# First tile pair of a three-layer transformer step handled one tile at a time, with zero products on TensorE before the tokens come

## What was changed

The first pair of x is loaded as two transfers of one tile, with the identity between them; the iota table comes after the ffn weights and has its own semaphore. Tile 0 and tile 1 each have their own variance, root, normalization, transposes and splits, in a new order on ScalarE and VectorE; the root of pair 1 comes after them. GpSimd writes zeros into a part of a buffer that is not in use yet, and TensorE multiplies these 16 times before the first transposes and 4 times between the transposes of the two tiles, into a bank that holds nothing then. In the parts left out of the diff, the semaphores and the counts of later roots are moved by one.

```diff
--- before.py
+++ after.py
@@ -220,11 +220,15 @@
         y_ps = [ps[:, 0:512], ps[:, 512:1024]]
         ge_ps, ht_ps = ps[:, GE * W:(GE + 1) * W], ps[:, HT * W:(HT + 1) * W]
         xt_ps, xt2_ps = ps[:, 2048:3072], ps[:, 3072:3584]
+        zeros = swap[:, 0, 0:P]
         ring_ps = ps[:, RING * W:(RING + 1) * W]
         xt_first = [xt_ps, ps[:, 1024:2048]]
 
-        first_in, const_in = sem("first_in"), sem("const_in")
-        x_in_pair = [sem("x_in_pair0"), sem("x_in_pair1"), sem("x_in_pair2")]
+        ident_ready, iota_ready, const_in = sem("ident_ready"), sem("iota_ready"), sem("const_in")
+        x_in_tile = [sem("x_in_tile0"), sem("x_in_tile1")]
+        x_in_pair = [None, sem("x_in_pair1"), sem("x_in_pair2")]
+        zero_done = sem("zero_done")
+        xh0_done, xt0_done, fxh0_done, fxl0_done = (sem(n) for n in ("xh0_done", "xt0_done", "fxh0_done", "fxl0_done"))
         x_in_rest = sem("x_in_rest")
         f_in = [sem(f"f{f}_in") for f in range(FPIECES)]
         raw_in = [sem(f"raw{k}_in") for k in range(RAWS)]
...
@@ -377,13 +381,15 @@
                 sp.dma_start(swap[0:half, slot, :], src[half:HD]).then_inc(swap_in[slot], 16)
                 sp.dma_start(swap[half:HD, slot, :], src[0:half]).then_inc(swap_in[slot], 16)
 
-            load_x(0, 1, x_in_pair[0])
-            load(first_in, (ident[:], ident_in), (iota[:], iota_in))
+            sp.dma_start(x[:, 0:D], x_in[0:P, :]).then_inc(x_in_tile[0], 16)
+            load(ident_ready, (ident[:], ident_in))
+            sp.dma_start(x[:, D:2 * D], x_in[P:2 * P, :]).then_inc(x_in_tile[1], 16)
             for f in range(2):
                 sp.dma_start(q_flat[:, f * W:(f + 1) * W], f_weights[f]).then_inc(f_in[f], 16)
             load_x(1, 1, x_in_pair[1])
             for f in range(2, FPIECES):
                 sp.dma_start(q_flat[:, f * W:(f + 1) * W], f_weights[f]).then_inc(f_in[f], 16)
+            load(iota_ready, (iota[:], iota_in))
             load_x(2, 1, x_in_pair[2])
             load_x(3, PAIRS - 3, x_in_rest)
             load(const_in, (cosq[:], cos_q), (sinq[:], sin_q), (cosk[:], cos_k), (sink[:], sin_k),
@@ -441,9 +447,12 @@
                         pe.wait_ge(ev0_done, EARLY[p][0] + 1)
 
             def gate_lora(phase, p):
-                pe.wait_ge(fxl_done, p + phase * PAIRS + 1)
+                if (phase, p) != (0, 0):
+                    pe.wait_ge(fxl_done, p + phase * PAIRS + 1)
                 early_read(phase, p - 1, 0)
                 for t in range(2):
+                    if (phase, p) == (0, 0):
+                        pe.wait_ge((fxl0_done, fxl_done)[t], 1)
                     for c in range(DC):
                         if phase == 0 and p == 0 and t == 0:
                             pe.wait_ge(wl_done, -(-(F_IN[c] + EW) // W))
@@ -651,8 +660,19 @@
                         bank_free(pe, ("tile", t))
                         tile_transposes(bank_of(("tile", t)), t, xh2[1])
 
-            pe.wait_ge(first_in, 16 * NDMA_FIRST)
-            first_transposes(0)
+            def zero_products(n):
+
+                for _ in range(n):
+                    pe.matmul(ring_ps[:, 0:P], zeros, zeros, start=True, stop=True, skip_group_check=True)
+
+            pe.wait_ge(zero_done, 1)
+            zero_products(16)
+            pe.wait_ge(ident_ready, 16)
+            pe.wait_ge(xh0_done, 1)
+            transposes(xt_ps, xh[0], range(DC)).then_inc(xt0_done, 1)
+            zero_products(4)
+            pe.wait_ge(xh_done, 1)
+            transposes(xt_ps, xh[0], range(DC, 2 * DC)).then_inc(xt_done, 1)
             for p in range(PAIRS):
                 ffn_position(0, p)
                 for n in EARLY.get(p, []):
...
@@ -833,26 +853,34 @@
                     act.wait_ge(o_done[t], i + 1)
                     split_hi(oT_hi[:, t, :], y_ps[t], oh_done[t])
                 if i == LAST_TURNED - 1:
-                    root(PAIRS + 2, 2, 4)
+                    root(PAIRS + 3, 2, 4)
                 if i == LAST_TURNED:
-                    act.wait_ge(nmr_done, PAIRS + 3)
+                    act.wait_ge(nmr_done, PAIRS + 4)
                     act.wait_ge(xt2_done, 2 * PAIRS - 2)
                     norm(PAIRS - 1, xh2[1], 2, xh2_done)
                 for piece in ready_in(i):
                     if piece[0] != "o":
                         ready(*piece)
 
-            root(0, 0, 2)
-            act.wait_ge(nmr_done, 1)
-            norm(0, xh[0], 0, xh_done)
+            def first_norm(t, done):
+                act.wait_ge(nmr_done, t + 1)
+                act.activation(xh[0][:, t * D:(t + 1) * D], x[:, t * D:(t + 1) * D], ACT.Identity,
+                               bias=nmr[:, t:t + 1], scale=rstd[:, t:t + 1]).then_inc(done, 1)
+
+            root(0, 0, 1)
+            first_norm(0, xh0_done)
+            root(1, 1, 2)
             ffn_hi(0)
+            act.wait_ge(xt0_done, 1)
+            split_hi(fx_hi[0][:, 0:D], xt_ps[:, 0:D], fxh0_done)
+            first_norm(1, xh_done)
             ffn_hi(1)
-            root(1, 2, 4)
             act.wait_ge(xt_done, 1)
-            split_hi(fx_hi[0], xt_ps, fxh_done)
+            split_hi(fx_hi[0][:, D:2 * D], xt_ps[:, D:2 * D], fxh_done)
+            root(2, 2, 4)
             for f in range(2, FPIECES):
                 ffn_hi(f)
-            act.wait_ge(nmr_done, 2)
+            act.wait_ge(nmr_done, 3)
             norm(1, xh[0], 2, xh_done)
             for p in range(PAIRS):
                 ffn_position(0, p)
...
@@ -1146,24 +1174,34 @@
                 else:
                     row_max(i + 1, 0)
 
-            for p in range(2):
-                dve.wait_ge(x_in_pair[p], 16)
-                for k in range(2):
-                    mm = stats(p, 2 * p, k)
-                mm.then_inc(bn_done, 1)
-                variances(p, 2 * p, 2 * p + 2)
-                if p == 0:
-                    for _ in root_steps(0, 0, 2):
-                        pass
+            for t in range(2):
+                dve.wait_ge(x_in_tile[t], 16)
+                stats(0, 0, t).then_inc(bn_done, 1)
+                if t == 0:
+                    variances(0, 0, 1)
+            for _ in root_steps(0, 0, 1):
+                pass
+            variances(1, 1, 2)
             ffn_lo(0)
+            for _ in root_steps(1, 1, 2):
+                pass
+            dve.wait_ge(fxh0_done, 1)
+            split_lo(fx_lo[0][:, 0:D], xt_ps[:, 0:D], fx_hi[0][:, 0:D], fxl0_done)
             ffn_lo(1)
-            for _ in root_steps(1, 2, 4):
+            dve.wait_ge(fxh_done, 1)
+            split_lo(fx_lo[0][:, D:2 * D], xt_ps[:, D:2 * D], fx_hi[0][:, D:2 * D], fxl_done)
+            dve.wait_ge(x_in_pair[1], 16)
+            for k in range(2):
+                mm = stats(1, 2, k)
+            mm.then_inc(bn_done, 1)
+            variances(2, 2, 4)
+            ffn_lo(2)
+            ffn_lo(3)
+            for _ in root_steps(2, 2, 4):
                 pass
-            dve.wait_ge(fxh_done, 1)
-            split_lo(fx_lo[0], xt_ps, fx_hi[0], fxl_done)
-            for f in range(2, FPIECES):
+            for f in range(4, FPIECES):
                 ffn_lo(f)
-            dve.wait_ge(first_in, 16 * NDMA_FIRST)
+            dve.wait_ge(iota_ready, 16)
             dve.wait_ge(x_in_pair[2], 16)
             for p in range(PAIRS):
                 if p == 1:
...
@@ -1222,6 +1260,7 @@
                 pool.wait_ge(qh_done, i + 1)
                 pool.tensor_tensor(q_lo[:, :, :], second_queries(i), f32(q_hi[:, :, :]), ALU.subtract).then_inc(ql_done, 1)
 
+            pool.memset(zeros, 0.0).then_inc(zero_done, 1)
             pool.wait_ge(const_in, 16 * NDMA_CONST)
             for p in sorted(EARLY):
                 if roped(EARLY[p]):
```

More of the change, by code:

```diff
@@ L50 @@
 GO = REP * D
-ROOTS1 = PAIRS + 3
+ROOTS1 = PAIRS + 4
 assert PAIRS == B and HALVES == 2 and FPIECES * W <= 2 * GO
@@ L271, in build @@
         acc_done = [sem("acc0_done"), sem("acc1_done")]
-        NDMA_FIRST, NDMA_CONST = 2, 6
+        NDMA_CONST = 6
         def f32(ap):
@@ L694, in ffn_position @@
                 n = p + phase * PAIRS + 1
-                c = p + (2, ROOTS1 + 1)[phase]
+                c = p + (3, ROOTS1 + 1)[phase]
                 ahead = p < PAIRS - 2
@@ L1118, in item @@
                     behind_stats(PAIRS - 1).then_inc(bn_done, 1)
-                    variances(PAIRS + 2, 2, 4)
+                    variances(PAIRS + 3, 2, 4)
                 if i in (ITEMS - 3, ITEMS - 2):
@@ L1180, in _ @@
             dequant("o", 0, REP - 1)
-            last_steps = root_steps(PAIRS + 2, 2, 4)
+            last_steps = root_steps(PAIRS + 3, 2, 4)
             for i in range(ITEMS):
```

## The computation

```python
x = x + 0.5 * ffn(layernorm(x))
x = x + attention(layernorm(x))
x = x + 0.5 * ffn(layernorm(x))

def ffn(x, base_W, gate_W, lora_A, lora_B):        # 28 experts, top 2, rank 8
    xf = x.reshape(B * S, D_in)
    base = xf @ base_W.T
    logits = xf @ gate_W.T
    top_vals, top_idx = jax.lax.top_k(logits, TOP_K)
    top_probs = jax.nn.softmax(top_vals / TEMP, axis=-1)
    gate_full = zeros.at[rows, top_idx].add(top_probs)
    h = jnp.einsum('nd,erd->ner', xf, lora_A)
    h = h * (gate_full * SCALING)[:, :, None]
    lora_out = jnp.einsum('ner,eor->no', h, lora_B)
    return base + lora_out
```

## The kernel as it stood

| | before |
|---|---|
| median of 3 runs | 1349.64 us (1349.03 to 1350.08) |
| the profiled execution's own time | 1349.0 us |
| its span in the trace | 1347.2 us |
| PE busy | 1306.2 us (97%) |
| DVE busy | 1121.0 us (83%) |
| ACT busy | 918.5 us (68%) |
| POOL busy | 802.2 us (60%) |

### One profiled run, no edit

How to read it: one execution, slowest core, us unless ns; L and a number is a source line. 1 busy time by engine, 2 the same in 40 slices (tenths; PEclk the granted TensorE clock), 3 DMA queues, 4 the chain that set the end, 5 groups by cost and what they waited for, 6 DMA issues and landing times.

```text
span 1347.2 us, 21499 instructions
## 1 busy us (share of the span) xinstructions
PE 1306.2 (97%) x7040; PEld 1110.4 (82%) x7040; DVE 1121.0 (83%) x2038; ACT 918.5 (68%) x2464; POOL 802.2 (60%) x652
## 2 busy tenths in 40 slices
PE   6999989999999999999999999999999999998998
PEld 5767777888888888888888888888888888877887
DVE  6677879888988898889888988898889888885664
ACT  4555667776777777777777777777777777776441
POOL 0023376767777777777777777777777776870000
PEclk9999989999999999999999999999999999999999
DMA  6012122312232223222322222223222322210011
GB/s 242 16 40 64 24 63 66 90 42 70 66 83 50 68 66 83 52 65 66 82 56 62 69 79 59 58 69 80 62 57 70 80 62 56 71 40 0 32 48 47
DMA packets 49582, 86.05 MB, mean 64 GB/s; under 512 B 7616, under 2 KB 8512, under 8 KB 49472
## 3 DMA queue, kind: packets, MB, share of 16 engines
q1 hardware_dynamic: 49472, 84.68, 23.4%
HBM read 38.52 MB, written 4.19 MB: 32 GB/s over the span
## 4 chain that ended last, share of the span: by engine, by line
PE 87%; DVE 5%; POOL 3%; ACT 3%; issue 1%; DMA 1%; DVEq 0%; POOLq 0%; SPq 0%; ACTq 0%
PE ps L419 17%; PE ps L420 17%; PE ps L421 17%; PE ps L544 12%; PE ps L545 12%; PE ps L572 4%; PE ps L595 4%; PE ps L588 2%; DVE bn L884 1%; PE ps L553 1%; DVE qT L1048 1%; PE ps L425 1%; POOL swap L1201 1%; POOL qT L1204 1%; POOL qT L1200 1%
## 5 line engine op out<-in xcount | busy, mean ns | idle before, releaser
L1048 DVE SCALAR_TENSOR_TENSOR qT<-ps,qks,qT 128x512 f32<-128x512 f32 x384 | 287.0, 748 | 45.3 <-ACT qT L763 15.9
L544 PE MATMUL ps<-xT_hi,codes 128*128 128x512 f32 x768 | 309.0, 402 | 4.2 <-DVE xT_lo L918 1.9
L545 PE MATMUL ps<-xT_lo,codes 128*128 128x512 f32 x768 | 301.5, 393 | 0.0
L770 ACT ACTIVATE probs<-ps,nmax 128x128 f32<-128x128 f32 (+1 forms) x512 | 209.4, 426 | 113.0 <-DVE nmax L1075 111.8
L1200 POOL TENSOR_TENSOR qT<-qT,cosq 128x512 f32<-128x512 f32 x128 | 165.7, 1295 | 100.3 <-DMA swap<-qT 77.3
L419 PE MATMUL ps<-w_hi,oT_hi 128*128 128x512 f32 (+1 forms) x544 | 216.0, 397 | 2.8 <-DVE oT_lo L918 2.8
L420 PE MATMUL ps<-w_hi,oT_lo 128*128 128x512 f32 (+1 forms) x544 | 212.4, 391 | 0.0
L421 PE MATMUL ps<-w_lo,oT_hi 128*128 128x512 f32 (+1 forms) x544 | 212.1, 390 | 0.0
L675 ACT ACTIVATE oT_hi<-ps 128x512 fp32r<-128x512 f32 (+1 forms) x144 | 86.2, 599 | 166.7 <-PE ps L421 129.4
L780 ACT ACTIVATE probs<-probs,rinv 128x128 f32<-128x128 f32 (+1 forms) x512 | 191.5, 468 | 0.8 <-DVE rinv L1079 0.8
L1200 POOL TENSOR_TENSOR kT<-kT,cosk 128x512 f32<-128x512 f32 x32 | 41.1, 1283 | 232.0 <-DMA swap<-kT 144.0
(11 more groups left out here) (109 smaller groups left out, 2921.9 us busy)
## 6 DMA issues: line engine op xcount, KB each, us to landing
swap<-qT SPq DMA_DIRECT2D x256, 128.0 KB, 2.3
raw<-qkv_codes SPq DMA_DIRECT2D x48, 256.0 KB, 3.4
swap<-kT SPq DMA_DIRECT2D x64, 128.0 KB, 2.3
raw<-o_codes SPq DMA_DIRECT2D x32, 256.0 KB, 2.9
scl<-o_scales SPq DMA_DIRECT2D x32, 256.0 KB, 3.4
out<-x SPq DMA_DIRECT2D x8, 512.0 KB, 2.8
x<-x_in SPq DMA_DIRECT2D x1, 2560.0 KB, 13.2
qT<-f_weights SPq DMA_DIRECT2D x8, 256.0 KB, 5.8
```

Source lines behind the costliest of these rows:

```text
L544: pe.matmul(to, codes[:, u, c, :], xT_hi[:, duo, c, :], start=True, stop=False, skip_group_check=True)
L545: pe.matmul(to, codes[:, u, c, :], xT_lo[:, duo, c, :], start=False, stop=True, skip_group_check=True).then_inc(p_done, 1)
L770: mm = act.activation(probs[:, at:at + w], s_ps[:, at:at + w], ACT.Exp, bias=nmax[:, t, h:h + 1], accum_out=rsum[:, t, h:h + 1])
L1048: dve.scalar_tensor_tensor(out=to, in0=bank_of((n, c)), scalar=scale_of(n, c), in1=to, op0=ALU.mult, op1=ALU.add).then_inc(ev_done, 1)
```

## A guess before measuring

The prediction took the chain of VectorE and ScalarE as the bound. Later work adds 1.3 us, or 3.5 in all if TensorE falls to its slow step; it forecast 1351.3 us, range 1348.6 to 1353.8.

## Measured

Run time stayed within half a per cent, up by 0.15%.

| | before | after |
|---|---|---|
| median | 1349.34 us (1347.09 to 1351.73, 19 runs) | 1351.38 us (1348.95 to 1353.47, 19 runs) |
| the profiled execution's own time | 1349.0 us | 1353.47 us |
| its span in the trace | 1347.2 us | 1351.7 us |
| PE busy | 1306.2 us | 1312.6 us (97%) |
| DVE busy | 1121.0 us | 1121.8 us (83%) |

The ratio after to before is 1.0015, with a 95% interval of 1.0008 to 1.0022: some 2.0 us slower. Single executions of one kernel spread over 4.5 us, twice the effect, so the comparison of two traces end to end says little (1351.7 against 1347.2). A point near the changed part serves better: the start of VectorE's first update of x, which waits for TensorE's last product of pair 0. It stood at 30.10 us before and stands at 32.70 after, and is called the mark from here on.

The account below looks back on a forecast made before the run.

Parts of the forecast that it names:

- The longer list of VectorE: VectorE before pair 0's gated values: second root chain of 1.2 us plus waits; gated values at 26.2 instead of 23.1 us.
- The hole: TensorE between pair 0's gate product and pair 1's transposes: idle from 14.7 to 20.0 us, awaiting ScalarE's norm.
- Its price: Cost at the hidden values' transposes, carried to the end: plus 1.3 us, or plus 3.5 if TensorE falls to its slow step.
- The later list: Later norm of pair 1 and gated values: hidden values' transposes at 26.2 instead of 24.89 us, plus 1.3 us.
- the fall of the clock: If TensorE falls back to its slow step while idle before pair 1's transposes: some 2 us more.
- Not TensorE bounds the kernel here: Start of the kernel, 4.96 to about 23.1 us: the chain of VectorE and ScalarE bounds it; VectorE hardly waits.
- the way to the other side: Waits overlap better, VectorE keeps its old end, earlier gate product passes on 3.5 us: 1346 us; faster by over 0.2%: 0.06.

## Looking back

### Why the prediction was right

The forecast was 1351.3 us, slower by 2 but most likely within 0.2%; measured were 1351.38 us against 1349.34 before and a ratio of 1.0015 (1.0008 to 1.0022).

**The main cause.** The change splits the first pair into two tiles on VectorE and ScalarE, and that makes their lists longer and adds three waits. ScalarE has normalized pair 1 at 19.4 us instead of 17.4, while TensorE is through with the gate product of pair 0 at 14.67 instead of 19.39. So TensorE waits 4.78 us. In that hole it falls to the lower clock level (granted clock 0.76 from 15 to 20 us and 0.55 from 20 to 25) and does the transposes of pair 1 and the start of the base product at half speed. The run that shows it has 16 more zero products in the hole, with the norm and the gates at the same moments: VectorE's first update of x, which waits for TensorE's last product of pair 0, came at 30.98 us instead of 32.70; before the change it came at 30.10. So of the 2.60 us lost there, 1.72 go with the slow step. The other 0.88 are the longer lists: half of it because pair 1 is normalized later, half because the gated values (the hidden values of the rank-8 part times their gates) then come later than TensorE wants them. That the clock falls in such a wait agrees with the Trainium skill, page "TensorE: Matmul & The Clock Gate", section "HAM oscillation — how this bites in real kernels", which tells of a kernel whose TensorE goes back to half rate whenever it waits for data between groups of products. A pause need not do that: with pair 1 normalized earlier TensorE kept the fast step through 3.01 us of waiting.

**The longer list of VectorE: right.** A second chain of root steps, and waits of 1.1, 0.7 and 0.8 us for the high parts of weight pieces 0, 1 and 2 were forecast. The waits measured 1.21, 0.80 and 0.79. The last low part of the weights was forecast at 20.7, measured 20.18; the gates 22.5 against 21.77; the gated values 26.2 against 25.57. All came 0.5 to 0.7 us earlier than forecast; nmr of tile 0 (what ScalarE's norm waits for), ready at 6.8 instead of near 7.1, accounts for 0.3 of that.

**The hole: right.** TensorE idle from 14.7 to 20.0 was forecast, measured 14.67 to 19.45.

**Its price: each term a little too high.** The later list was put at 1.3 us and measured 0.88, with the hole filled; the fall of the clock was put at "some 2 us" and measured 1.72. (The two make 3.3 us, where the prediction writes 3.5.) They are not steps one behind the other, as the prediction adds them: once the clock falls, TensorE reaches the gated values 2.0 us after they are ready (27.53 against 25.57) and does not wait for them. The prediction left open whether the clock falls, and its time of 1351.3 was a mean between 1350.9 without and 1353.1 with it. It fell in both traces, so the condition should have been the likely case. That the figure agrees to 0.1 us is largely luck: the forecast has the change at 1.7 us, and in the two traces of the changed kernel the first update of x came 2.60 and 3.17 us later.

**"Not TensorE bounds the kernel here": wrong.** The prediction read VectorE's full list and the gates starting right behind the gate product as a sign that VectorE set the pace. (They started 0.04 us behind it, at 19.43 against 19.39, not 0.2.) But in the trace of before TensorE ran without a pause from the start of the gate product to the transposes of the hidden values at 24.89 us, while the gated values were ready at 23.10: TensorE was the later by 1.8 us. The run that shows it has the zero products alone in the kernel before. There the gate product took 3.05 us instead of 5.22, the hidden transposes started at 22.81, and the kernel took 1344.58 us, 0.9966 of the kernel before (0.9954 to 0.9979). VectorE's list does set the gates (18.96 in that run, 2.1 us behind the gate product), but not the time at which TensorE goes on. The step from "VectorE is busy" to "VectorE bounds" failed; a comparison of the moment at which each side was ready would have caught it. For the same reason the way to the other side, a gate product passed on "as 3.5 us" with VectorE at its old end, was priced too high: with the zeros alone the gate product ended 2.53 us earlier, and only 2.08 reached the hidden transposes, because TensorE then waited for the gated values. The false step did not spoil the forecast, since after the change VectorE and ScalarE make pair 1 late, and the hole that counts comes from that.

**Zeros and order by tiles do not add up.** At the update of x the zeros alone gave 2.07 us, the order by tiles alone cost 2.31, and the two together cost 2.60. With the order by tiles the norm of pair 1 sets when TensorE goes on; a gate product that ends earlier mostly makes the hole larger: without zeros it is 4.24 us, with them 4.78.

**What stays open.** The updates of x keep these distances to within 0.1 us up to 148 us, and not behind that. Three things were seen. First, the granted clock from 150 to 155 us was 0.70 in one trace of the kernel before and 1.00 in the other, which was 0.6 to 0.9 us earlier from 200 us on. Second, in two traces of the changed kernel and one of the kernel with pair 1 normalized earlier, TensorE waited 4 or 5 times for normalized probabilities between 500 and 1200 us, 1.5 to 1.7 us in all; in two traces of the kernel before, the one with the hole filled and the one with the order by tiles alone it never did, and with the zeros alone once, for 0.3 us. The first of these waits in the changed kernel, at 800 us, leads back over GpSimd to a transfer of 3.83 us (qT into swap) that began at 790.13. Third, between 1190 and 1250 us TensorE waited 2.1 us for such probabilities with the hole filled and with the zeros alone, and 3.0 to 3.4 us in all other traces. This fits that filling the hole gained about 4 us in the median and only 1.72 at the update of x, and that the zeros alone gained 4.6 us and only 2.07. But it is one trace or two of each kernel, and both profiled executions of the changed kernel (1353.47 and 1354.27 us) lay above its median. How much of these waits belongs to the medians was not settled, nor what starts them, nor whether the change causes them.

The waits of TensorE between 500 and 1200 us, in the changed kernel and in its second trace; the columns are total us, times, longest:

```profile
PE ps L604 <- ACT probs L800: 1.5, 4, 0.5
```

```profile
PE ps L604 <- ACT probs L800: 1.7, 5, 0.5
```

### What to carry to other kernels

Before a stage is split to start sooner, list when each input of the next meeting point is ready, on every engine: here the first tile came sooner, and the meeting point behind it (norm of the next pair, gated values) later. Products on zeros pay where TensorE would be at its slow step and has its inputs waiting; where they only bring it sooner to a wait, they give nothing, and the wait itself must be filled or removed. With runs that spread by 4 us, the start of the first instruction that depends on all of the change tells effects of 1 us that a few medians hardly can. It has a spread of its own, which a second trace shows: 0.01 us in the kernel before, 0.57 in the changed one.

### What the hardware showed

- The granted clock does not show the slow start. In the trace of before it reads 1.00 from 10 to 20 us, while 252 columns went every 0.21 us until 18.8 and every 0.12 after; in the changed kernel, with zero products ahead, the same products went every 0.12 us for the most part from 11.55 on. The durations must be read beside it.
- The length of one pause does not decide whether the clock falls. With pair 1 normalized earlier it held through 3.01 us and fell at the next pause of 2.56 us, 5.9 us of work later.
- The clock can fall when TensorE is already back at work. With the order by tiles alone the pause of 4.24 us ended at 19.91, and the granted clock was 1.00 from 19 to 20 us, 0.77 from 20 to 21 and 0.50 from 21 to 22.
- The same kernel with the same pause (4.78 and 4.79 us, ended at 19.45 and 19.77) came back to the fast step at 24.20 us in one trace and at 24.95 in another. That is 0.43 us more of the slow step, which makes about 0.25 of the 0.57 us by which the first update of x came later (33.27 against 32.70).
